# A vision block with product-key experts: float16 turns of places and weight parts, a quarter of the row one-hots on ScalarE, softmax sums and weights on VectorE

## The chip, the cores and the metric

One core of a Trainium2 chip runs the whole program. The metric is the device time in microseconds of one execution; a smaller time is better. Engines are named as in the profile: PE (TensorE matmuls), PEld (its weight loads), DVE (VectorE), ACT (ScalarE), POOL (GpSimd), SP (SyncE, which here only starts DMAs). Times are us unless marked ns. On this kernel, a difference of less than about 0.5% (4.3 us) can't be told from no change.

## The reference, cut to what matters

64 images give 2304 tokens of 256 features. A patch projection, a gated recurrent block and an MLP come first; the change touches none of that. The last part is a product-key mixture of experts over every token, and it is where the change lies:

```python
sim = jnp.einsum('pbnhd,hkpd->pbnhk', q, keys)          # 2 x 8 heads x 64 keys
sx, ix = jax.lax.top_k(sim[0], TOPK)                    # TOPK = 8
sy, iy = jax.lax.top_k(sim[1], TOPK)
all_scores = (sx[..., :, None] + sy[..., None, :]).reshape(b, n, H, TOPK * TOPK)
all_indices = (ix[..., :, None] * NUM_KEYS + iy[..., None, :]).reshape(...)
scores, pk = jax.lax.top_k(all_scores, TOPK)
indices = jnp.take_along_axis(all_indices, pk, axis=-1)  # 64 experts of 4096 for each token
h = gelu_new(jnp.einsum('bnd,bnhkd->bnhk', x, down_embed[indices]))
h = jax.nn.softmax(scores, axis=-1) * h
out = jnp.einsum('bnhk,bnhkd->bnd', h, up_embed[indices])
```

## The kernel before, in words

The first part of the program (to about 266 us) is the patch projection, the recurrent block and the MLP. The second part, the experts, works on 9 blocks i = 0 to 8 of 256 tokens, each of two tiles r = 0 and 1 of 128 tokens (tile T = 2i + r). Instead of gathering rows, it computes all 4096 expert activations for each token and multiplies them by a dense matrix of softmax weights, which is made of one-hots: expert number = 32 a + b, with a in 0..127 and b in 0..31, and for each of a token's 64 picks a row one-hot of a (128 wide) and a column one-hot of b (32 wide) that carries the weight.

For one tile the steps are these:

- PE `sim`: scores for all keys (L1084, L1101). ACT `copy_sims` brings them to SBUF (L776).
- DVE `top_keys`: the 8 best keys of 16 rows (MAX8 L1538), all pair sums (L1540), their indices (L1545), the indices as numbers (L1548, L1549).
- DVE `top_pairs`: the 8 best pairs of each head (L1559, L1563), then the picked key numbers (L1569 to L1582). After L1559 POOL starts `exps_step`: exponentials of the scores (L608, L611). Then POOL `weights`: sum, reciprocal and softmax weight of each pick (L623 to L628).
- DVE `experts`: places a and b of each pick, into `picks` (L1589 to L1593).
- PE `turn_picks`: three float32 transposes (a, b, weight; L1117) bring the picks from the free axis to the partitions. ACT `copy_turned` copies them out of PSUM as float16 pairs, and the weight in float32 as well (L761, L766).
- DVE `hots`: the low half of the weight (L1603), the column one-hots (L1617), the row one-hots `hot_a` (L1618, 64 picks x 128), and the column one-hots times the weight halves (L1622, L1623), in two halves that PE can use one after the other.
- PE `spread`: small matmuls of row and column one-hots (L1131), 4 units u = 0 to 3 of 16 picks. DVE `products` multiplies the result with the activations (L1632, 8 pieces in a ring of 6 buffers), ACT `product_parts` rounds that to float16 (L797), POOL `product_rests` makes the rest (L644), and PE `up` multiplies by the up table (L1144, 96 matmuls for a tile).
- PE `down` makes the activations of the next block in 16 pieces of 12 matmuls (L1015), into two PSUM banks in turn. ACT `gelus` reads each piece (L788) before PE may write the next but one. POOL splits the features of the block after (`split_features`, L636).

Each engine has one instruction stream, written out by hand; engines wait for one another by semaphores only. So the order of the work is the order in the code. In the second half of block i, PE does `spread` of tile 2i + 1 with the first `down` pieces of block i + 1 between the units, more `down` pieces up to number 7, `turn_picks` of tile 2i + 2 (`turn_picks(i + 1, 0, ...)`), the other `down` pieces with two `sim`, and then block i + 1 begins with `spread` of tile 2i + 2, which waits for `hots`. DVE does `products`, `top_keys`, `top_pairs` and `experts` of tile 2i + 3, and `hots` of tile 2i + 2. The transposes wait for `pick_weights_ready` (`s_pk`), which `weights` gives.

Of the kernel before, what the change touches and what calls it, by code (L numbers as in the profile page):

```python
# [15 lines left out]
P = 128  # L16
# [75 lines left out]
def vit_tower_kernel(nc, t):  # L92
    ctx = ExitStack()
    with ctx:
# [10 lines left out]
        ident = sb("ident", [P, P])  # L105
        row_exp = sb("row_exp", [P, PICKS])
        neg_one = sb("neg_one", [P, HEADS])
# [82 lines left out]
        turned_w = carve(PAIRS)  # L190
        at[0] += (PH * NKEYS // 2) - P // 2 - PAIRS
# [54 lines left out]
        iota_row = sb("iota_row", [P, EA], F16)  # L246
# [12 lines left out]
        picks = sb("picks", [P, 2, 3, 2, PICKS])  # L259
        turned = sb("turned", [P, 3, PAIRS, 2], F16)  # L260
        at_a, at_b, wt_hi = turned[:, 0], turned[:, 1], turned[:, 2]
        wt_lo = sb("wt_lo", [P, PAIRS, 2], F16)
# [66 lines left out]

        folded_bias = ps[:, 6:8, :].rearrange("p a b -> p (a b)")  # L330
# [71 lines left out]
        s_b6 = sem("turn_bank_free")  # L402
# [10 lines left out]
        s_vf = sem("turned_free")  # L413
        s_oh = sem("onehots_ready")
# [105 lines left out]
        def _(pool):  # L520
            chain = [0]

            def link(ins):
# [6 lines left out]
                               base=0, pattern=[[-1, P]], channel_multiplier=1).then_inc(s_const, 1)  # L530
            pool.memset(exps[:, :], 1.0)
            pool.memset(row_exp[:, :], float(np.exp(1.0))).then_inc(s_const, 1)
            pool.memset(neg_one[:, :], -1.0)
# [3 lines left out]
            pool.iota(iota_row[:, :], pattern=[[1, EA]], base=0, channel_multiplier=0,  # L537
                      allow_small_or_imprecise_dtypes=True).then_inc(s_const, 1)

            pool.wait_ge(s_const, 5)  # L540
# [61 lines left out]
            chain[0] += HALVES * BPH  # L602

# [10 lines left out]

            def weights(T, r):

                e3 = exps[:, :].rearrange("p (h k) -> p h k", h=HEADS)
                pool.wait_ge(s_e, T + 1)
                if T > 1:
                    pool.wait_ge(s_v, T - 1)  # L620
                by_4 = exps_in[:, 0:HEADS * 4].rearrange("p (h k) -> p h k", h=HEADS)
                by_2 = exps_in[:, HEADS * 4:HEADS * 6].rearrange("p (h k) -> p h k", h=HEADS)
                link(pool.tensor_tensor(by_4, e3[:, :, 0:4], e3[:, :, 4:8], ALU.add))  # L623
                link(pool.tensor_tensor(by_2, by_4[:, :, 0:2], by_4[:, :, 2:4], ALU.add))
                link(pool.tensor_tensor(norm_z[:, :], by_2[:, :, 0], by_2[:, :, 1], ALU.add))
                link(pool.tensor_scalar(norm_z[:, :], norm_z[:, :], 1.0 / W_SCALE, None, ALU.mult))
                link(pool.tensor_tensor(inv_z[:, :], norm_z[:, :], neg_one[:, :], ALU.pow))
                pool.tensor_tensor(picks[:, r, 2, :, :].rearrange("p m (h k) -> p m h k", h=HEADS),  # L628
                                   e3.unsqueeze(1).to_broadcast([P, 2, HEADS, TOPK]),
                                   inv_z[:, :].unsqueeze(1).unsqueeze(3).to_broadcast([P, 2, HEADS, TOPK]),  # L630
                                   ALU.mult).then_inc(s_pk, 1)
# [16 lines left out]
            def block_rests(i, par):  # L648
                product_rests(i, par, 0)
                exps_step(2 * i + 2)  # L650
                weights(2 * i + 2, 0)
# [4 lines left out]
                weights(2 * i + 3, 1)  # L656

            split_features(1, feat_parts[1], 1)
            for T in range(2):
                exps_step(T)  # L660
                weights(T, T)
# [7 lines left out]
        def _(act):  # L669
# [7 lines left out]
            act.wait_ge(s_const, 3)  # L677
# [78 lines left out]
            def copy_turned(T):  # L756

                act.wait_ge(s_v, T + 1)
                for m in range(2):
                    p0 = m * PAIRS  # L760
                    nc.scalar.activation(  # L761
# [980 lines left out]
```

## Time and profile before

| | |
|---|---|
| runs (us) | 855.47, 856.15, 859.69; median 856.15 |
| profiled execution: time, span | 857.7, 855.9 |
| mean granted clock of PE | 0.968 of full speed |
| busy share of the span | PE 92%, PEld 74%, DVE 83%, ACT 41%, POOL 63% |
| chain that ended last | PE 59%, DVE 31%, issue 4%, ACT 2%, POOL 2% |

Busy shares are averages over two very different parts. In the experts' part the profile's strip of 40 slices shows PE at 9 or more tenths in nearly every slice, DVE at 9, POOL at 8 or 9 and ACT between 2 and 7. The chain that ended last says that PE sets the time over most of the program and DVE over a third of it. The execution's time is 1.8 us over its span, which is what lies around the span.

### The profile page before, as it was taken

What the parts mean: (1) busy time and instruction counts of PE and PEld (TensorE: products, weight loads), DVE (VectorE), ACT (ScalarE), POOL (GpSimd) and SP (SyncE); (2) the same over time, 40 slices, a digit from 0 to 9 for tenths busy, and PEclk for the clock granted to TensorE, in tenths of its full rate; (3) what the DMA queues carried; (4) which work ended last, traced back from release to release, by engine and by line L of the source; (5) the groups of instructions that cost most, each with busy time, mean ns of one, the idle gap of its engine ahead of it and who ended that gap; (6) DMA issues with size and microseconds to landing.
All of it is one profiled execution on the core that took longest, in us unless ns stands there. A gap on an engine that the chain in (4) does not pass through costs nothing.

```text
span 855.9 us, 23404 instructions
## 1 busy us (share of the span) xinstructions
PE 789.7 (92%) x9750; PEld 631.3 (74%) x9750; DVE 714.4 (83%) x2364; ACT 350.4 (41%) x572; POOL 536.5 (63%) x350
## 2 busy tenths in 40 slices
PE   7979999989998968875999999999999999999878
PEld 5746777747777846663887887888878878888767
DVE  3866895665898688999999999999999999999880
ACT  1573330363422224631365174453560743534530
POOL 0201521102422109899899898998998989989971
PEclk9999999999999979996999999999999999999989
DMA  9902015900011050000000000000000000000000
GB/s 344 375 16 84 20 38 214 355 26 1 19 38 56 2 209 13 3 2 13 27 3 15 26 10 8 27 14 28 2 15 26 8 9 27 14 16 3 14 15 13
DMA packets 14266, 45.97 MB, mean 54 GB/s; under 512 B 1872, under 2 KB 10704, under 8 KB 12624
## 3 DMA queue, kind: packets, MB, share of 16 engines
q1 hardware_dynamic: 13152, 44.05, 13.5%
q8 instruction: 77, 1.26, 0.6%
q10 hardware_dynamic: 1008, 0.42, 0.2%
q14 instruction: 29, 0.24, 0.1%
HBM read 33.19 MB, written 11.27 MB: 52 GB/s over the span
## 4 chain that ended last, share of the span: by engine, by line
PE 59%; DVE 31%; issue 4%; ACT 2%; POOL 2%; DMA 1%; DVEq 0%
PE ps L1144 21%; PE ps L1015 10%; PE ps L1131 7%; PE ps L946 6%; PE ps L970 5%; DVE arena L1618 4%; PE ps L1101 4%; DVE arena L1347 3%; DVE top_i L1545 3%; DVE arena L1314 2%; DVE arena L1346 2%; DVE top_v L1538 2%; PE ps L1044 2%; DVE pick L1563 1%; DVE arena L1540 1%
## 5 line engine op out<-in xcount | busy, mean ns | idle before, releaser
L1015 PE MATMUL ps<-arena 128*128 128x256 f16 x1728 | 200.9, 276 | 2.7 <-ACT arena L788 2.7
L1144 PE MATMUL ps<-arena 128*128 128x256 f16 x1728 | 200.1, 275 | 1.5 <-DVE arena L1641 1.5
L1015 PEld LDWEIGHTS ps<-arena 128*128 128x128 f16 x1728 | 168.5, 99 | 27.7 <-ACT arena L788 3.9
L1144 PEld LDWEIGHTS ps<-arena 128*128 128x128 f16 x1728 | 166.6, 98 | 26.0 <-issue 3.6
L611 POOL TENSOR_TENSOR exps<-row_exp,exps_in 128x56 f32<-128x56 f32 x18 | 167.0, 9275 | 1.4
L545 POOL TENSOR_TENSOR rstd<-var_eps,neg_half 128x3 f32<-128x3 f32 (+1 forms) x18 | 18.8, 1046 | 187.9 <-DVE var_eps L1308 127.6
L788 ACT ACTIVATE arena<-ps,act_scale 128x512 f32<-128x512 f32 x144 | 98.5, 686 | 83.0 <-PE ps L1015 81.8
L644 POOL TENSOR_TENSOR arena<-arena 128x512 f16<-128x512 f32 x96 | 130.2, 1389 | 0.5 <-ACT arena L797 0.5
L797 ACT ACTIVATE arena<-arena 128x512 f16<-128x512 f32 x96 | 68.6, 776 | 85.8 <-DVE arena L1632 85.3
L970 PE MATMUL ps<-arena 128*128 128x384 f16 x504 | 89.9, 338 | 7.1 <-issue 4.5
L1131 PEld LDWEIGHTS ps<-arena 64*128 64x128 f16 x4608 | 63.4, 94 | 35.1 <-DVE arena L1623 21.0
L1131 PE MATMUL ps<-arena 64*128 64x32 f16 x4608 | 71.0, 174 | 17.1 <-DVE arena L1623 15.0
L970 PEld LDWEIGHTS ps<-arena 128*128 128x128 f16 x504 | 50.0, 101 | 43.6 <-issue 9.5
L1618 DVE TENSOR_TENSOR arena<-iota_row,turned 128x8192 f16<-128x8192 f16 x18 | 80.6, 4478 | 0.6
L1632 DVE SCALAR_TENSOR_TENSOR arena<-arena,prod_scale,ps 128x512 f32<-128x512 f32 x96 | 67.3, 744 | 12.5 <-PE ps L1131 11.9
L986 PE MATMUL ps<-arena 128*128 128x256 f32 x288 | 64.3, 381 | 3.3 <-issue 1.9
L644 POOL TENSOR_TENSOR arena<-ring_more,arena 128x512 f16<-128x512 f32 x48 | 63.1, 1338 | 4.5 <-ACT arena L797 4.5
L776 ACT ACTIVATE arena<-ps,sim_out 128x512 f32<-128x512 f32 x36 | 24.7, 687 | 100.3 <-PE ps L1101 96.0
L986 PEld LDWEIGHTS ps<-arena 128*128 128x128 f32 x288 | 53.9, 190 | 11.7 <-issue 4.7
L1545 DVE FIND_INDEX8 top_i<-top_v,arena 128x8 uint16<-128x64 f32 x288 | 56.3, 214 | 0.0
L1101 PE MATMUL ps<-w_sim,arena 128*128 128x512 f16 x216 | 55.1, 393 | 0.8 <-DVE arena L1515 0.8
L946 PE MATMUL ps<-arena 128*128 128x256 f32 x216 | 50.6, 396 | 3.3 <-issue 3.3
(185 smaller groups left out, 1125.7 us busy)
## 6 DMA issues: line engine op xcount, KB each, us to landing
arena<-in_patches SPq DMA_DIRECT2D x4, 1152.0 KB, 12.4
arena<-in_up SPq DMA_DIRECT2D x1, 4096.0 KB, 27.1
up_parts_dram<-arena SPq DMA_DIRECT2D x1, 4096.0 KB, 11.2
arena<-in_down SPq DMA_DIRECT2D x1, 4096.0 KB, 13.8
arena<-up_parts_dram SPq DMA_DIRECT2D x1, 4096.0 KB, 12.0
arena<-in_patches SPq DMA_DIRECT2D x6, 384.0 KB, 12.2
resid_dram<-arena SPq DMA_DIRECT2D x6, 384.0 KB, 2.3
feat_dram<-arena SPq DMA_DIRECT2D x6, 384.0 KB, 2.8
```

Source lines behind the costliest of these rows:

```text
L611: pool.tensor_tensor(exps[:, :].rearrange("p (h k) -> p h k", h=HEADS)[:, :, 1:TOPK], row_exp[:, 0:HEADS * (TOPK - 1)].rearrange("p (h k) ...
L644: pool.tensor_tensor(act_parts[:, par, :, at:at + 16, 1], ring_slot(i, r, ch), act_parts[:, par, :, at:at + 16, 0], ALU.subtract).then_inc ...
L788: nc.scalar.activation(acts[:, par, 2 * q:2 * q + 2, :], ps[:, q % 2, :].rearrange("p (b n) -> p b n", b=2), ACT.Gelu_apprx_tanh, scale=ac ...
L946: ins = nc.tensor.matmul(row_slot(j), patches[:, k, j, c, :], w_tok[:, c, :], start=(c == 0), stop=(c == KC - 1))
L970: ins = nc.tensor.matmul(out_slot(OUT_USE[kind, k] + n), w[:, v, c, n * P:(n + 1) * P], cols[:, n_c % 2, x, c * BLK:(c + 1) * BLK], start= ...
L986: ins = nc.tensor.matmul(row_slot(j), hidden[:, n, j * P:(j + 1) * P], w_mlp2[:, n, :], start=(n == 0), stop=(n == HC - 1))
L1015: ins = nc.tensor.matmul(ps[:, q % 2, b * GT:(b + 1) * GT], down_parts[:, 2 * q + b, w, c * EA:(c + 1) * EA], parts[:, x, c * GT:(c + 1) * ...
L1101: ins = nc.tensor.matmul(ps[:, 6, :], parts[:, x, c * GT + r * P:c * GT + (r + 1) * P], w_sim[:, w, c, n * 512:(n + 1) * 512], start=(m == ...
L1131: ins = nc.tensor.matmul(ps[:, 2 + u % 2 * 2 + m, p * EB:(p + 1) * EB], hot_a[p0:p0 + PAIRS, tt, :], part[p0:p0 + PAIRS, tt, :], start=(n ...
L1144: ins = nc.tensor.matmul(ps[:, 7, r * DIM:(r + 1) * DIM], act_parts[:, par, b, r * P:(r + 1) * P, x], up_parts[:, b, w, :], start=(b == 0 ...
L1545: ins = V.max_index(top_i[:, h, :], top_v[:, h, :], sims[:, h * NKEYS:(h + 1) * NKEYS])
L1618: V.tensor_tensor(pairwise(hot_a), places_row(EA), of_pick(at_a, EA), ALU.is_equal)
```

## The change

- **Turns.** `picks` is float16 and has four parts instead of three: 32 a, b, and the high and low half of the weight. PE does four float16 transposes per tile against a float16 identity. ACT's two copies of a half are 512 wide instead of 384, the two float32 copies of the weight go, and two copies of 16 columns with the sign turned (`minus_a`) come.
- **Weights.** POOL's `weights` (six instructions per tile) is gone. DVE has a `weights` of five instructions: sum, reciprocal, weight, its high half, its low half. It is called for tile 2i + 2 behind `top_keys` of tile 2i + 3, and for tile 2i + 3 behind `hots` of tile 2i + 2. DVE's L1603 goes, and the two copies L1548 and L1549 become one.
- **Row one-hots of the last unit.** DVE makes them for 48 picks instead of 64 (6144 elements instead of 8192). For the last 16 picks ACT makes them: one Abs per pick, |32 n - 32 a|, and two Relu of 1 - that, over 8 picks each. `spread` of unit 3 waits for them (`last_unit_onehots_ready`).
- Constants: a float16 identity, two index rows; all engines wait for seven constants instead of three or five.

```diff
@@ sizes
-        picks = sb("picks", [P, 2, 3, 2, PICKS])
-        turned = sb("turned", [P, 3, PAIRS, 2], F16)
+        picks = sb("picks", [P, 2, 4, 2, PICKS], F16)
+        pick_w = sb("pick_w", [P, PICKS])
+        turned = sb("turned", [P, 4, PAIRS, 2], F16)
+        turn_bank = ps[:, 6, 0:2 * P].bitcast(F16).rearrange("p (m n) -> p m n", m=4)
@@ ACT
+            def last_unit(T, first, end):
+                act.wait_ge(s_na, 2 * T + 2)
+                if T:
+                    act.wait_ge(s_g, 8 * T)
+                for n in range(first, end):
+                    nc.scalar.activation(hot_a[:, PAIRS - UNIT + n, :], iota_a[:, :], ACT.Abs,
+                                         bias=minus_a[:, n:n + 1]).then_inc(s_far, 1)
+            def last_unit_hots(T, n):
+                act.wait_ge(s_far, UNIT * T + UNIT // 2 * (n + 1))
+                at = PAIRS - UNIT + UNIT // 2 * n
+                part = hot_a[:, at:at + UNIT // 2, :].rearrange("p t n -> p (t n)")
+                nc.scalar.activation(part, part, ACT.Relu, bias=exps[:, 0:1], scale=-1.0).then_inc(s_oha, 1)
-            gelus(1, 1, TURN_FIRST, PRE)
+            for n in range(4):
+                gelus(1, 1, TURN_FIRST + n, TURN_FIRST + n + 1)
+                last_unit(0, 3 * n, 3 * n + 3)
+            gelus(1, 1, TURN_FIRST + 4, PRE)
+            last_unit(0, 12, UNIT)
+            for n in range(2):
+                last_unit_hots(0, n)
...
@@ PE
-                for m in range(3):
-                    ins = nc.tensor.transpose(ps[:, 6, m * P:(m + 1) * P],
-                                              picks[:, r, m, :, :].rearrange("p a b -> p (a b)"), ident[:, :])
+                for m in range(4):
+                    ins = nc.tensor.transpose(turn_bank[:, m, :],
+                                              picks[:, r, m, :, :].rearrange("p a b -> p (a b)"),
+                                              ident_h[:, :])
+                if u == 3:
+                    pe.wait_ge(s_oha, 2 * (2 * i + r) + 2)
@@ DVE
+            def weights(T, r, lk):
+                dve.wait_ge(s_e, T + 1)
+                e3 = exps[:, :].rearrange("p (h k) -> p h k", h=HEADS)
+                lk(V.tensor_reduce(norm_z[:, :], e3, AX_X, ALU.add))
+                lk(V.reciprocal(inv_z[:, :], norm_z[:, :]))
+                lk(V.scalar_tensor_tensor(out=pick_w[:, :].rearrange("p (h k) -> p h k", h=HEADS), in0=e3,
+                                          scalar=W_SCALE,
+                                          in1=inv_z[:, :].unsqueeze(2).to_broadcast([P, HEADS, TOPK]),
+                                          op0=ALU.mult, op1=ALU.mult))
+                w_2 = pick_w[:, :].unsqueeze(1).to_broadcast([P, 2, PICKS])
+                lk(V.tensor_copy(picks[:, r, 2, :, :], w_2))
+                V.tensor_tensor(picks[:, r, 3, :, :], w_2, picks[:, r, 2, :, :], ALU.subtract).then_inc(s_pk, 1)
-                V.tensor_tensor(wt_lo[:, :, :], turned_w.unsqueeze(2).to_broadcast([P, PAIRS, 2]),
-                                wt_hi, ALU.subtract).then_inc(s_vf, 1)
-                V.tensor_tensor(pairwise(hot_a), places_row(EA), of_pick(at_a, EA), ALU.is_equal)
+                V.tensor_tensor(pairwise(hot_a)[:, 0:near], places_row(iota_a, EA)[:, 0:near], of_pick(at_a, EA)[:, 0:near],
+                                ALU.is_equal) \
+                    .then_inc(s_vf, 1)
                 if more:
                     top_keys(T + 3, lk)
+                    weights(T + 2, 0, lk)
                     top_pairs(T + 3, lk)
                     experts(1, lk)
                 final(i, 0)
                 if more:
                     hots(T + 2, lk)
+                    weights(T + 3, 1, lk)
```

On DVE, in the second half of a block, these rows stood between the indices of `top_keys` of tile 2i + 3 and the first steps of `top_pairs`:

```order
L1548 TENSOR_SCALAR top_f<-top_i 128x64 [waits dve_chain]
L1549 CAST top_f<-top_i 128x64
L1559 MAX score<-arena 128x8 [waits exponents_ready]
L1559 MAX score<-arena 128x8 x7
L1224 MEMSET spare 128x1 [waits dve_chain]
```

At the same place there stands now:

```order
L1569 CAST top_f<-top_i 128x128 [waits dve_chain]
L1618 TENSOR_REDUCE norm_z<-exps 128x8 [waits exps_ready]
L1619 RECIPROCAL inv_z<-norm_z 128x8 [waits dve_chain]
L1620 SCALAR_TENSOR_TENSOR pick_w<-exps,inv_z 128x64 [waits dve_chain]
L1625 CAST picks<-pick_w 128x128 [waits dve_chain]
L1626 TENSOR_TENSOR picks<-pick_w,picks 128x128 [waits dve_chain]
L1577 MAX score<-arena 128x8 x8
L1245 MEMSET spare 128x1 [waits dve_chain]
```

The weights of tile 2i + 2, which POOL had finished soon after this half began, are now made here, and the search for pairs of tile 2i + 3 stands behind them.

On ACT, before block 0 (L788 is a gelu of block 1, L797 a product part of tile 0, L761 and L766 the copy of tile 1's turn), the rows were:

```order
L788 ACTIVATE arena<-ps,act_scale 128x512 [waits down_ready] x5
L797 ACTIVATE arena<-arena 128x32x16 [waits spread_multiplied] x4
L761 ACTIVATE turned<-ps 64x384 [waits picks_turned]
L766 ACTIVATE arena<-ps 64x64
```

They are now (L786 is the gelu, L758 an Abs, L766 a Relu, L795 a product part):

```order
L786 ACTIVATE arena<-ps,act_scale 128x512 [waits down_ready]
L758 ACTIVATE arena<-iota_a,arena 128x128 [waits last_unit_places_ready]
L758 ACTIVATE arena<-iota_a,arena 128x128 x2
L786 ACTIVATE arena<-ps,act_scale 128x512 [waits down_ready]
L758 ACTIVATE arena<-iota_a,arena 128x128 [waits last_unit_places_ready]
L758 ACTIVATE arena<-iota_a,arena 128x128 x3
L766 ACTIVATE arena<-arena,exps 128x1024 [waits last_unit_distances_ready] x2
L795 ACTIVATE arena<-arena 128x32x16 [waits spread_multiplied] x4
L744 ACTIVATE arena<-ps 64x16 [waits picks_turned]
L747 ACTIVATE turned<-ps 64x512
```

The last two of five gelus are shown: three Abs stand behind each of the first four, four behind the last, and two Relu ahead of the first product part. In the blocks from i = 1 on the same thirteenth to sixteenth Abs and the Relu stand between and behind the last gelus and score copies of the block; for tile 2i + 1 all of them stand together behind the score copies.

## Rows read from the trace of the kernel before

**Rows 1.** Windows: block 3; us, PE, PEld, DVE, ACT, POOL busy, clock, DMA

```profile
517.71:575.22 57.51, 57.10 (x932) 47.26 (x932) 54.78 (x207) 27.60 (x46) 52.76 (x33) 1.00 0.05 16
```

**Rows 2.** Waits of PE from 460 us to the end: total, times, longest

```profile
PE ps L1131 <- DVE arena L1623: 9.0, 6, 3.8
```

**Rows 3.** Timeline of PE, end of block 3: start, us, what, idle before

```profile
546.29 0.97 PE L1131 MATMUL ps<-arena 64*128 64x32 f16 x64
...
552.29 8.69 PE L1015 MATMUL ps<-arena 128*128 128x256 f16 x78
560.81 0.49 PE L1117 MATMUL ps<-ident,picks 128*128 128x128 f32 x3
...
575.22 0.96 PE L1131 MATMUL ps<-arena 64*128 64x32 f16 x64 [0.41 <-DVE arena L1623]
```

**Rows 4.** Timeline of DVE: before block 0, in block 0, end of block 3

```profile
329.19 0.69 DVE L1540 TENSOR_TENSOR arena<-top_v 128x512 f32<-128x512 f32 x1
...
353.12 1.41 DVE L1632 SCALAR_TENSOR_TENSOR arena<-arena,prod_scale,ps 128x512 f32<-128x512 f32 x2
...
555.88 1.67 DVE L1540 TENSOR_TENSOR arena<-top_v 128x512 f32<-128x512 f32 x1
...
561.08 1.10 DVE L1559 MAX8 score<-arena 128x8 f32<-128x64 f32 x8
...
567.89 0.28 DVE L1603 TENSOR_TENSOR wt_lo<-arena,turned 128x128 f16<-128x128 f32 x1
...
569.35 4.42 DVE L1618 TENSOR_TENSOR arena<-iota_row,turned 128x8192 f16<-128x8192 f16 x1
```

**Rows 5.** Timeline of POOL, second half of block 3

```profile
549.16 0.41 POOL L628 TENSOR_TENSOR picks<-exps,inv_z 128x128 f32<-128x128 f32 x1
549.53 2.54 POOL L644 TENSOR_TENSOR arena<-arena 128x512 f16<-128x512 f32 x2
...
562.75 9.28 POOL L611 TENSOR_TENSOR exps<-row_exp,exps_in 128x56 f32<-128x56 f32 x1
```

**Rows 6.** Groups of DVE by form: count, busy us, mean ns, idle before

```profile
L1593 DVE SCALAR_TENSOR_TENSOR picks<-upper,keys_xy 128x128 f32<-128x128 f16 x18 | 5.1, 285 | 0.0
...
L1549 DVE CAST top_f<-top_i 128x64 f16<-128x64 uint16 x18 | 3.1, 172 | 0.0
```

**Rows 7.** Groups of ACT by form

```profile
L723 ACT ACTIVATE arena<-ps,gate_bias,ring_more 128x384 f32<-128x384 f32 x36 | 23.7, 670 | 11.7 <-PE ps L970 11.4
...
L766 ACT ACTIVATE arena<-ps 64x64 f32<-64x64 f32 x36 | 7.4, 206 | 0.0
L744 ACT ACTIVATE arena<-ps 128x384 f32<-128x384 f32 x12 | 5.8, 486 | 52.7 <-PE ps L893 52.7
L782 ACT ACTIVATE arena<-feat 128x512 f16<-128x512 f32 x9 | 5.5, 618 | 0.3 <-POOL arena L561 0.3
```

**Rows 8.** Timeline of ACT: block 0, and second half of block 3

```profile
349.90 2.75 ACT L797 ACTIVATE arena<-arena 128x512 f16<-128x512 f32 x4 [1.06 <-DVE arena L1632]
...
356.38 1.27 ACT L788 ACTIVATE arena<-ps,act_scale 128x512 f32<-128x512 f32 x2
...
548.25 1.44 ACT L797 ACTIVATE arena<-arena 128x512 f16<-128x512 f32 x2 [11.72 <-DVE arena L1632]
```

**Rows 9.** Timeline of PE: block 0, start of block 1, block 8

```profile
357.13 1.48 PE L1015 MATMUL ps<-arena 128*128 128x256 f16 x12 [1.31 <-ACT arena L788]
...
374.94 1.77 PE L1131 MATMUL ps<-arena 64*128 64x32 f16 x128 [1.79 <-DVE arena L1623]
...
402.69 1.04 PE L1131 MATMUL ps<-arena 64*128 64x32 f16 x64 [4.27 <-DVE arena L1623]
403.66 1.46 PE L1144 MATMUL ps<-arena 128*128 128x256 f16 x6
...
805.21 1.03 PE L1131 MATMUL ps<-arena 64*128 64x32 f16 x64 [3.35 <-DVE arena L1623]
...
824.94 0.98 PE L1131 MATMUL ps<-arena 64*128 64x32 f16 x64 [3.81 <-DVE arena L1623]
```

More of the change, by code:

```diff
@@ L258, in vit_tower_kernel @@
         upper = sb("upper", [P, PICKS], F16)
-        picks = sb("picks", [P, 2, 3, 2, PICKS])
-        turned = sb("turned", [P, 3, PAIRS, 2], F16)
-        at_a, at_b, wt_hi = turned[:, 0], turned[:, 1], turned[:, 2]
-        wt_lo = sb("wt_lo", [P, PAIRS, 2], F16)
+        picks = sb("picks", [P, 2, 4, 2, PICKS], F16)
+        pick_w = sb("pick_w", [P, PICKS])
+        turned = sb("turned", [P, 4, PAIRS, 2], F16)
+        at_a, at_b, wt_hi, wt_lo = [turned[:, m] for m in range(4)]
         ring_more = sb("ring_more", [P, RING_MORE, 512])
@@ L613, in exps_step @@
                                    ALU.pow).then_inc(s_e, 1)
[L615 to L631, printed above, removed]
             def split_features(i, parts, par):
@@ L660, in _ @@
                 exps_step(T)
-                weights(T, T)
             for i in range(NBLK - 1):
@@ L837, in block_of_two @@
                     copy_sims(2 * i + 3, True)
+                for n in range(2):
+                    last_unit(2 * i + 1, n * (UNIT // 2), (n + 1) * (UNIT // 2))
+                    last_unit_hots(2 * i + 1, n)
                 product_parts(i, par, 1, 0, 4)
@@ L850, in block_of_two @@
                     copy_turned(2 * i + 2)
-                    gelus(i + 1, other, GATE if i else MID, LAST_SIM)
+                    if i:
+                        for n in range(4):
+                            gelus(i + 1, other, GATE + n, GATE + n + 1)
+                            last_unit(2 * i + 2, 3 * n, 3 * n + 3)
+                        gelus(i + 1, other, GATE + 4, LAST_SIM)
+                    else:
+                        gelus(i + 1, other, MID, LAST_SIM)
+                        last_unit(2 * i + 2, 0, 12)
                 if i + 2 < NBLK:
@@ L857, in block_of_two @@
                     copy_sims(2 * i + 4, True, 1, 2)
+                if more:
+                    for n in range(2):
+                        last_unit_hots(2 * i + 2, n)
             for i in range(NBLK):
@@ L1078, in bank6_free @@
                 if turns:
-                    pe.wait_ge(s_b6, 2 * turns)
+                    pe.wait_ge(s_tv, 2 * turns)
                 if sim_halves:
@@ L1585, in experts @@
             def experts(r, lk):
-                twice_x, key_y = keys_xy[:, 0, :], keys_xy[:, 1, :]
-                lk(V.tensor_scalar(upper[:, :], key_y, float(EB), None, ALU.is_ge))
-                V.tensor_tensor(picks[:, r, 0, :, :], twice_x.unsqueeze(1).to_broadcast([P, 2, PICKS]),
-                                upper[:, :].unsqueeze(1).to_broadcast([P, 2, PICKS]), ALU.add) \
-                    .then_inc(s_simsf, 1)
-                V.scalar_tensor_tensor(out=picks[:, r, 1, :, :],
-                                       in0=upper[:, :].unsqueeze(1).to_broadcast([P, 2, PICKS]), scalar=-float(EB),
-                                       in1=key_y.unsqueeze(1).to_broadcast([P, 2, PICKS]),
-                                       op0=ALU.mult, op1=ALU.add).then_inc(s_ab, 1)
+                key_x, key_y = keys_xy[:, 0, :], keys_xy[:, 1, :]
@@ new lines, in experts @@
+                lk(V.tensor_scalar(upper[:, :], key_y, float(EB), float(EB), ALU.is_ge, ALU.mult))
+                upper_2 = upper[:, :].unsqueeze(1).to_broadcast([P, 2, PICKS])
+                V.scalar_tensor_tensor(out=picks[:, r, 0, :, :], in0=key_x.unsqueeze(1).to_broadcast([P, 2, PICKS]),
+                                       scalar=2.0 * EB, in1=upper_2, op0=ALU.mult, op1=ALU.add).then_inc(s_simsf, 1)
+                V.tensor_tensor(picks[:, r, 1, :, :], key_y.unsqueeze(1).to_broadcast([P, 2, PICKS]), upper_2,
+                                ALU.subtract).then_inc(s_ab, 1)
@@ L1680, in _ @@
             top_keys(1, lk)
+            weights(0, 0, lk)
             top_pairs(1, lk)
@@ L1683, in _ @@
             hots(0, lk)
+            weights(1, 1, lk)
             for i in range(NBLK):
```

56 lines of the change are left out of this document (28 added, 28 removed).

## The prediction

> **What bounds the kernel now.** I read the strip of 40 slices and the chain first, then windows by block, then who PE waits for, then the stretches around those waits. In the experts' part PE sets the pace: of the 57.51 us of block 3 it works 57.10 [rows 1]. What is left are waits for the one-hots of DVE, which come in six places after 460 us, 9.0 us in all [rows 2]: 0.41 at the end of block 3 [rows 3], 3.35 before block 8 and 3.81 in block 8 [rows 9], so about 0.46 in each of the four others counting that first one ((9.0 - 3.35 - 3.81) / 4, blocks 3 to 6). Blocks 1 and 2 end with no such wait. In the program's first two blocks PE waits 1.31 for a gelu, 1.79 and 4.27 for one-hots [rows 9]. So DVE is a close second, ACT and POOL stand behind. Whatever PE has to wait for anew costs time in full, less these small waits. No DMA is moved or added, and the constants on POOL come in the first microseconds, ahead of any work; I cost them at nothing.
>
> **Turns.** Three float32 transposes take from 560.81 to 561.14 (0.49 with the last one's tail) [rows 3], 0.11 each. A float16 matmul of 256 columns takes 8.69 / 78 = 0.11 [rows 3], so one of 128 columns about 0.055 and four 0.22. Gain 0.11 per turn where PE sets the pace. Bounds: 0 (each transpose costs as before for its half width) to 0.2.
>
> **Row one-hots on DVE.** 4.42 for 64 picks [rows 4]; a quarter less is -1.1. The low half of the weight, 0.28, goes too [rows 4]. So each `hots` is 1.4 shorter.
>
> **Weights on DVE.** Five small instructions, four followed by a wait for their own end. The trace has none of them. The nearest rows are a copy of 64 (0.172) and a two-input operation of 128 (0.285) [rows 6]; so five cost 0.86 to 1.43. I take 1.28 with the gaps, nearer the upper end, since two of them are 128 wide, one is a reciprocal, and each wait adds some 0.04. Over a block DVE loses 2.8 and gains 2.6: nearly nothing. What matters is the place.
>
> **The turn of tile 2i + 2 becomes late.** Its weights are now made behind `top_keys` of tile 2i + 3. In block 3 PE comes to this turn at 560.81 [rows 3]; DVE comes to the place where the weights now stand at 561.08, where the first search of `top_pairs` began [rows 4]. Before, POOL had these weights at 549.57 [rows 5], 11 us early. Behind the turn on PE stand the other `down` pieces, two `sim` and the next `spread`: all of it slips.
>
> How far DVE is at that moment depends on POOL. The pair sums take 0.69 where POOL is not at a product rest, and 1.67 in block 3 [rows 4]. They end at 557.55; the rests began at 549.53 with 1.25 each [rows 5], so one ended at about 557.0, and the sums finished 0.55 behind it: they waited for the rest in flight. The first rest began when `weights` let POOL go (549.57); its input, ACT's first part, was ready at 549.0 [rows 8]. In the new kernel POOL is free then, and the rests begin about 0.65 earlier (0.5, and 0.15 since `hots` no longer holds up the first product); the end that the sums wait for moves with them: 1.67 becomes about 1.0. The Trainium skill (GPSIMD Engine Reference, Specifications) says that POOL's SBUF interface is shared with VectorE, with contention for DVE instructions that have two SBUF inputs; the pair sums agree (0.69 against 1.67). By that rule two of the five weight instructions could wait for POOL as well; no row shows them.
>
> So DVE comes to the place at 560.4, ends the weights at 561.7, and with 0.1 for the signal the turn runs at 561.8, 1.0 late. Blocks 3 to 6: +1.0, less 0.46 of wait that is filled, less 0.11 = +0.43 each, 1.7 in all. Blocks 1 and 2: +0.9 each, 1.8. The turn of tile 2i + 1 isn't late (its weights end 1.3 behind `hots`, and PE reaches it behind two units), so it gives -0.11 seven times: -0.8. The exponentials are in time for both: in block 3 they end at 572.0 [rows 5], the second `weights` would want them near 575. **Blocks 1 to 6: +2.7.** Block 7 ends in the long wait (3.35), so DVE's own chain counts there: -1.4 + 1.28 - 0.65 = **-0.75**. In block 8 only `hots` is left on the chain into the wait of 3.81: -1.4, and +0.2 because POOL's rests start later beside it: **-1.2** (-0.7 to -2).
>
> **Sixteen Abs and two Relu on ACT.** A copy of 64 takes 0.206, of 512 0.618 [rows 7], so one of 128 about 0.265. Two pointer operands add 0.184 to 384 columns (0.670 against 0.486) [rows 7], one 0.09: an Abs is 0.36. Two gelus of 0.686 in 1.27 [rows 8] overlap by 0.10, so one Abs every 0.26 (0.2 to 0.36), a Relu of 1024 every 1.1: 6.4 per tile. In the steady blocks ACT is busy 27.6 of 57.5 [rows 1], and each batch is done before unit 3: for tile 2i + 2 about 2.4 ahead by my count of the instructions between. With three Abs behind a gelu, ACT needs 0.58 + 0.78 = 1.36 a piece, PE 1.31; the late turn covers that. The Trainium skill (ScalarE: Activation LUTs, What ACT_TABLE_LOAD costs) gives 280 ns + 0.833 per element with one pointer operand and 93 of overlap: 387 ns, or one every 0.29. With that the sum would be 0.6 higher, by the step below.
>
> Before block 0 nothing covers it. ACT's last gelu ended at 348.84, and its first product part began at 349.90 [rows 8]. Now the gelus end some 0.4 later (longer copies, 1.36 a piece), then four Abs and two Relu, 3.4: the first part begins at 352.6, 2.7 late. The ring lets DVE's product 7 start only behind POOL's second rest (352.6 + 0.78 + 2 x 1.25 = 355.9), so the products end at 356.6 instead of 354.5 [rows 4], +2.1. Gelu 10 comes 2.8 late (before: 356.38 [rows 8]), so PE waits for it to 359.9 instead of 357.13 [rows 9]: a wait of 3.4. After waits of 3.35 and 4.27 PE ran slow for a while (six matmuls 1.46 [rows 9] where they take 0.66 at 0.11), so I add 1.5, twice the 0.8 that those six lost, because more matmuls follow at once here (0 to 3). PE, which came at 373.15 (374.94 less 1.79), comes at 377.4; DVE, 374.94 + 2.1 - 1.4, is ready at 375.6. Spread of tile 1 starts 2.5 later. From there to block 1 DVE leads (4.27 of wait), its length the same to 0.1; PE's shorter wait there spares 0.6 of the slow stretch. **Start: +1.8** (0 to +4).
>
> **Sum**: 1.8 + 2.7 - 0.75 - 1.2 = +2.55 on the profiled execution's 857.7 (span 855.9 and 1.8 around it): 860.25. That execution lies 1.55 over the median of the runs, 856.15; against that, **858.7**.
>
> **Rivals.**
> *The turn is late in full (0.30).* POOL's rests keep their phase, the pair sums their 1.67: the turn is 1.65 late in blocks 3 to 6 (+2.6), block 7 gains 0.65 less, the start is nearer +3.5. 857.7 + 2.55 + 2.6 + 0.65 + 1.7 = 865.2, less 1.55: 863.7. For it: nothing but a start of 0.65 earlier moves the phase. Against: POOL loses what held it.
> *ACT becomes the wait (0.08).* No overlap, one Abs every 0.36: the step between gelus is 1.66 against 1.31, some 0.5 per block behind the turn, six times, and 1.7 more at the start: 858.7 + 3.0 + 1.7 = 863.4. The Trainium skill's rule (same page, Rules for kernel authors) to use VectorE, not ScalarE, for relu speaks for it: DVE made these one-hots in 1.1. It decides only where ACT is waited for.
> *Faster (0.11).* DVE reaches the weights 1 us or more before 561.08, where this decides: pair sums at 0.69 (-1.0) and five instructions at 0.86 + 0.1 leave the turn 0.25 late. Then blocks 3 to 6 give -0.3 each, blocks 1 and 2 +0.1 each, turns -0.8, block 7 -1.5, block 8 -2, the start -0.5: -5.8, which is 850.4.
>
> **How the numbers follow.** My case 0.51, the rivals as above. Its own range, from the bounds, is 855.5 to 861.5. Holding eight of ten over all cases: 853 to 865.5, which leaves out most of the faster case and the slow one's tail. Within 0.5% (4.3 us) is 851.9 to 860.4: same 0.52, slower 0.37, faster 0.11.
>
> **What would show it.** Right: PE idle of about 1 us before the turn of tile 2i + 2 in blocks 1 to 6, released by DVE's last weight instruction; hardly any wait before `spread` of blocks 2 to 7; pair sums near 1.0 to 1.2; a wait of over 3 for a gelu in block 0; a wait of about 1.7 before block 8 (3.35 less PE's 0.9 and DVE's 0.75). Wrong: no idle at that turn (weights cheaper, or DVE earlier), gelus that PE waits for in every block, or `spread` of unit 3 waiting for ACT.

## The result, and the profile after

The changed kernel took 860.16 us (median of 5 runs, 858.97 to 860.76), the kernel before, beside it on the same chip, 856.69: a ratio of 1.004, with a 95% interval of 1.0026 to 1.0053. It is a little slower, by less than what counts here as a difference. Its profiled execution took 860.16 with a span of 858.4; the span of before was 855.9.

The waits of PE from 402 us to the end, where [rows 2] gave those of before from 460 us (columns: line, what it waited for, us in total, times, longest):

```profile
PE ps L1152 <- DVE arena L1653: 6.4, 3, 2.8
PE ps L1135 <- issue: 4.4, 6, 1.0
PE ps L1165 <- DVE arena L1671: 2.6, 2, 1.9
PE ps L1152 <- issue: 1.5, 6, 0.4
PE ps L1165 <- issue: 1.0, 1, 1.0
PE ps L1033 <- issue: 0.4, 1, 0.4
```

`spread` is now L1152, the turn L1135, `up` L1165, `down` L1033, `sim` L1102 and L1119. The waits for one-hots before `spread` are gone except before block 1 (2.79), before block 8 (1.43) and once in block 8 (2.13). In their place the turn waits six times. The rows of PE, then of DVE, then of POOL at the end of block 3, where [rows 3, 4, 5] are those of before, show for what:

```profile
554.46 8.69 PE L1033 MATMUL ps<-arena 128*128 128x256 f16 x78
564.09 0.38 PE L1135 MATMUL ps<-ident_h,picks 128*128 128x128 f16 x4 [0.94 <-issue]
564.31 8.14 PE L1033 MATMUL ps<-arena 128*128 128x256 f16 x72
...
578.03 0.96 PE L1152 MATMUL ps<-arena 64*128 64x32 f16 x64
```

```profile
549.56 1.41 DVE L1662 SCALAR_TENSOR_TENSOR arena<-arena,prod_scale,ps 128x512 f32<-128x512 f32 x2 [1.39 <-PE ps L1152]
...
558.06 1.18 DVE L1561 TENSOR_TENSOR arena<-top_v 128x512 f32<-128x512 f32 x1
...
562.39 0.39 DVE L1569 CAST top_f<-top_i 128x128 f16<-128x128 uint16 x1
562.70 0.21 DVE L1618 TENSOR_REDUCE norm_z<-exps 128x8 f32<-128x64 f32 x1
562.94 0.20 DVE L1619 RECIPROCAL inv_z<-norm_z 128x8 f32<-128x8 f32 x1
563.18 0.23 DVE L1620 SCALAR_TENSOR_TENSOR pick_w<-exps,inv_z 128x64 f32<-128x64 f32 x1
563.44 0.23 DVE L1625 CAST picks<-pick_w 128x128 f16<-128x128 f32 x1
563.70 0.29 DVE L1626 TENSOR_TENSOR picks<-pick_w,picks 128x128 f16<-128x128 f32 x1
```

```profile
551.20 2.55 POOL L631 TENSOR_TENSOR arena<-arena 128x512 f16<-128x512 f32 x2 [5.96 <-ACT arena L795]
```

The five weight instructions run from 562.70 to 563.99, and the turn starts at 564.09. The profile calls this wait "issue" because it finds no releaser; the last weight instruction ends 0.1 ahead of it in each of these blocks.

The starts of the blocks on PE (first row of `spread`) give the account:

| stretch | before | after | difference | predicted |
|---|---|---|---|---|
| to block 1 | 402.69 | 402.56 | -0.13 | +1.8 |
| blocks 1 to 6 | 345.20 | 349.35 | +4.15 | +2.7 |
| block 7 | 57.32 | 56.78 | -0.54 | -0.75 |
| block 8 to the end | 50.69 | 49.71 | -0.98 | -1.2 |
| span | 855.9 | 858.4 | +2.5 | +2.55 |

That the sum of the spans comes out is luck: two of its terms are off in opposite directions, and 1.27 of the first one's error lies in a part of the program that the change doesn't touch. By the medians of the runs the difference is 3.5, not 2.5.

ACT's rows from 402 us on, with the mean ns of one behind the busy time, where [rows 7] had nothing of the kind:

```profile
L786 ACT ACTIVATE arena<-ps,act_scale 128x512 f32<-128x512 f32 x112 | 76.3, 681 | 19.1 <-PE ps L1033 17.0
L758 ACT ACTIVATE arena<-iota_a,arena 128x128 f16<-128x128 f16 x240 | 75.1, 390 | 0.0
L766 ACT ACTIVATE arena<-arena,exps 128x1024 f16<-128x1024 f16 x31 | 34.8, 1144 | 0.5
```

An Abs takes 390 ns, and three in a row 0.97, so one more costs 0.29; a Relu takes 1.14. The forecast had 0.36 and 0.26. The Trainium skill (ScalarE: Activation LUTs, What ACT_TABLE_LOAD costs) states 280 ns + 0.833 per element and 93 of overlap, from which 387 ns and 0.29 follow as an estimate: the trace agrees with the page, and not with the forecast's estimate from rows of copies.

### The profile page after: what moved, and what is told of

It is laid out like the page before. It is cut to its first block, busy times and chain, and to the rows that moved or that the text cites. A ratio compares the mean times of both kernels' runs of the same rounds, so it can differ in the third digit from the quotient of the medians.

```text
span 858.4 us, 23725 instructions
## 1 busy us (share of the span) xinstructions
PE 783.2 (91%) x9743; PEld 627.6 (73%) x9768; DVE 706.1 (82%) x2418; ACT 468.8 (55%) x896; POOL 434.4 (51%) x243
## 4 chain that ended last, share of the span: by engine, by line
PE 66%; DVE 22%; issue 4%; ACT 4%; POOL 3%; DMA 1%; DVEq 0%; ACTq 0%
PE ps L1165 20%; PE ps L1033 19%; PE ps L1152 6%; PE ps L964 6%; PE ps L1119 5%; PE ps L988 4%; DVE arena L1368 3%; DVE arena L1335 2%; DVE arena L1646 2%; DVE arena L1367 2%; PE ps L1062 2%; DVE row_max L1447 1%; DVE stats L1322 1%; DVE top_i L1566 1%; POOL rstd L552 1%
## 5 line engine op out<-in xcount | busy, mean ns | idle before, releaser
L1033 PE MATMUL ps<-arena 128*128 128x256 f16 x1728 | 201.3, 275 | 5.1 <-ACT arena L786 4.7
L1165 PE MATMUL ps<-arena 128*128 128x256 f16 x1728 | 199.8, 275 | 3.8 <-DVE arena L1671 2.6
L1033 PEld LDWEIGHTS ps<-arena 128*128 128x128 f16 x1728 | 166.4, 99 | 32.2 <-ACT arena L786 7.9
L1165 PEld LDWEIGHTS ps<-arena 128*128 128x128 f16 x1728 | 166.7, 98 | 28.3 <-issue 5.0
L786 ACT ACTIVATE arena<-ps,act_scale 128x512 f32<-128x512 f32 x144 | 97.9, 682 | 53.1 <-PE ps L1033 51.1
L758 ACT ACTIVATE arena<-iota_a,arena 128x128 f16<-128x128 f16 x288 | 90.1, 391 | 0.0
L795 ACT ACTIVATE arena<-arena 128x512 f16<-128x512 f32 x96 | 67.4, 772 | 31.6 <-DVE arena L1662 30.9
L1152 PEld LDWEIGHTS ps<-arena 64*128 64x128 f16 x4608 | 63.4, 93 | 27.1 <-issue 13.7
L1152 PE MATMUL ps<-arena 64*128 64x32 f16 x4608 | 71.0, 174 | 11.0 <-DVE arena L1653 6.7
L1004 PE MATMUL ps<-arena 128*128 128x256 f32 x288 | 64.3, 381 | 3.3 <-issue 1.9
L1646 DVE TENSOR_TENSOR arena<-iota_a,turned 128x6144 f16<-128x6144 f16 x18 | 61.4, 3411 | 0.6
L1119 PE MATMUL ps<-w_sim,arena 128*128 128x512 f16 x216 | 54.3, 389 | 4.3 <-issue 2.3
```

Of the source, the lines that this page charges most:

```text
L758: nc.scalar.activation(hot_a[:, PAIRS - UNIT + n, :], iota_a[:, :], ACT.Abs, bias=minus_a[:, n:n + 1]).then_inc(s_far, 1)
L786: nc.scalar.activation(acts[:, par, 2 * q:2 * q + 2, :], ps[:, q % 2, :].rearrange("p (b n) -> p b n", b=2), ACT.Gelu_apprx_tanh, scale=ac ...
L795: nc.scalar.activation(act_parts[:, par, :, at:at + 16, 0], ring_slot(i, r, ch), ACT.Copy).then_inc(s_hi, 1)
L1004: ins = nc.tensor.matmul(row_slot(j), hidden[:, n, j * P:(j + 1) * P], w_mlp2[:, n, :], start=(n == 0), stop=(n == HC - 1))
L1033: ins = nc.tensor.matmul(ps[:, q % 2, b * GT:(b + 1) * GT], down_parts[:, 2 * q + b, w, c * EA:(c + 1) * EA], parts[:, x, c * GT:(c + 1) * ...
L1119: ins = nc.tensor.matmul(ps[:, 6, :], parts[:, x, c * GT + r * P:c * GT + (r + 1) * P], w_sim[:, w, c, n * 512:(n + 1) * 512], start=(m == ...
```

## The experiments

Three theories were to be told apart: the late turn of tile 2i + 2 costs the time; DVE is the bound, and a wait removed in one place comes back in another; ACT's Abs and Relu cost it. The ratios below are against the kernel before, run beside each, with their 95% intervals.

**Early weights.**

```diff
+                if more:
+                    weights(T + 2, 0, lk)
                 products(i, par, 1)
                 if more:
                     top_keys(T + 3, lk)
-                    weights(T + 2, 0, lk)
```

> The weights of tile 2i+2 stand ahead of the second products instead of behind the searches of tile 2i+3; nothing else moves. Theory (the late turn costs the time): DVE waits 1.39 us for PE at that place in block 3 anyway, so the 1.29 us of weights lie in its idle time, the turn is on time, and PE's waits ahead of it (0.63, 0.94, 0.94, 0.38, 1.02, 0.44, together 4.35) go; the last of them goes into the wait before block 8, which itself loses 1.29 because DVE's chain is shorter. So 3.9 + 1.3 = 5.2 less: about 855, 0.6% under the changed kernel. Rival one (DVE is the bound, and the wait only moves from the turn to the one-hots of the next spread): only the 1.3 of block 7 comes, about 859. Rival two (ACT's Abs and Relu set the pace of the gelus behind the turn): the wait moves to the gelus, 858 to 860, with idle of PE that ACT's gelu ends in every block.

Measured: 856.56, ratio 0.9994 (0.9983 to 1.0005), so about 0.46% under the changed kernel's 1.004, which is 3.9 us. The six waits at the turn are gone. But the gain is 1.3 short, and the rows show where: PE's 12 pieces behind the turn of block 4, and ACT beside them.

```profile
619.95 0.39 PE L1135 MATMUL ps<-ident_h,picks 128*128 128x128 f16 x4
620.17 8.49 PE L1033 MATMUL ps<-arena 128*128 128x256 f16 x72
```

```profile
622.09 0.69 ACT L786 ACTIVATE arena<-ps,act_scale 128x512 f32<-128x512 f32 x1
622.68 0.97 ACT L758 ACTIVATE arena<-iota_a,arena 128x128 f16<-128x128 f16 x3
623.55 0.67 ACT L786 ACTIVATE arena<-ps,act_scale 128x512 f32<-128x512 f32 x1
624.12 0.97 ACT L758 ACTIVATE arena<-iota_a,arena 128x128 f16<-128x128 f16 x3
625.00 0.67 ACT L786 ACTIVATE arena<-ps,act_scale 128x512 f32<-128x512 f32 x1
```

In the kernel before, the same row of block 3, which [rows 3] leaves out, was:

```profile
561.14 8.02 PE L1015 MATMUL ps<-arena 128*128 128x256 f16 x72
```

The 72 matmuls take 8.49, in all six blocks, instead of 8.02; the gelus follow each other every 1.45 while PE makes a piece in 1.31. No wait stands in the list, since each gap is too small to be shown; the row is just longer. So a second wait, ACT's, stood behind the late turn and came forth when that was removed: six times 0.47 = 2.8, of which the changed kernel paid 0.85 already (its rows are 8.14, once 8.27).

**Weights on POOL.** The six instructions of before come back on POOL ahead of the product rests, with two more for the float16 parts; DVE's `weights` goes.

```diff
@@ POOL
                 exps_step(2 * i + 2)
+                weights(2 * i + 2, 0)
...
                 exps_step(2 * i + 3)
+                weights(2 * i + 3, 1)
@@ POOL, in weights, behind the reciprocal
+                link(pool.tensor_tensor(pick_w[:, :].rearrange("p (h k) -> p h k", h=HEADS), e3,
+                                        inv_z[:, :].unsqueeze(2).to_broadcast([P, HEADS, TOPK]), ALU.mult))
+                link(pool.tensor_copy(picks[:, r, 2, :, :], w_2))
+                pool.tensor_tensor(picks[:, r, 3, :, :], w_2, picks[:, r, 2, :, :], ALU.subtract).then_inc(s_pk, 1)
@@ DVE
-                    weights(T + 2, 0, lk)
-                    weights(T + 3, 1, lk)
```

> Softmax sums, reciprocal, weights and their two float16 parts all made by POOL again, ahead of the product rests; float16 turns and ACT's one-hots stay as in the changed kernel. Theory (late turn): the turn's waits of 4.35 us go as in the run with the early weights, and DVE is 2.6 shorter per block, less 0.6 of longer pair sums, so that the wait before block 8 (1.43) goes whole: 5.8 less, about 854.5. Rival one (DVE bound): less still, since DVE's whole 2 us per block would come off: 850 or less. Rival two (ACT's chain): 858 to 860.

Measured: 857.33, ratio 0.9998 (0.9988 to 1.0008). That is 2.8 more than was expected. The turn waits in none of blocks 1 to 7, but the 72 matmuls take 8.49 here too, which the expectation left out, and the turn of block 8 waits 0.75 for POOL. DVE was busy 51.2 us per block (mean of blocks 2 to 4) instead of 53.4 with early weights, and the time was no shorter: DVE is not the bound in blocks 1 to 6.

**Two Abs behind a gelu, early weights.**

```diff
-                        for n in range(4):
-                            gelus(i + 1, other, GATE + n, GATE + n + 1)
-                            last_unit(2 * i + 2, 3 * n, 3 * n + 3)
-                        gelus(i + 1, other, GATE + 4, LAST_SIM)
+                        for n in range(6):
+                            gelus(i + 1, other, GATE + n, GATE + n + 1)
+                            last_unit(2 * i + 2, 2 * n, 2 * n + 2)
```

> Early weights as before, and ACT makes two Abs behind each of six gelus instead of three behind each of four; their number stays. In the run with the early weights alone the 12 pieces behind the turn took 8.49 us instead of 8.02 in all six blocks, because a gelu and three Abs take ACT 1.45 and a piece of PE 1.31. Theory (behind the late turn stands a second wait, ACT's): a gelu and two Abs take about 1.16, the pieces are back at 8.02, six times 0.47 = 2.8 less than with the early weights alone: 853.7, 0.4% under the kernel before. Rival (DVE is next: the one-hots of the next spread come late once PE is faster): less than 1 us, 855.6 or more, with waits before spread.

Measured: 853.65, ratio 0.9959 (0.9944 to 0.9974), as expected. The same two rows of block 4:

```profile
619.95 0.39 PE L1134 MATMUL ps<-ident_h,picks 128*128 128x128 f16 x4
620.18 8.08 PE L1032 MATMUL ps<-arena 128*128 128x256 f16 x72
```

**Two Abs behind a gelu, weights late.** The same diff on the changed kernel itself.

> The changed kernel with two Abs behind each of six gelus; the weights stay in their late place. Theory (the late turn covers most of ACT's delay): the pieces behind the turn took 8.14 here against 8.02, so six times 0.12 = 0.7 less at most, 859.5: the cost of ACT shows only once the turn is on time. Rival (the two costs stand side by side and add): 2.8 less, 857.4.

Measured: 859.51, ratio 1.0038 (1.0024 to 1.0052). So the edit that is worth 2.9 with the turn on time is worth 0.2 to 0.7 behind a late one, which the intervals can't tell from nothing. Two waits in a row on the same engine don't add: the first gives ACT the time to catch up.

**Row one-hots all on DVE.** Abs, Relu and the negated copies go from ACT.

```diff
-                near = PAIRS - UNIT
+                near = PAIRS
...
-                for n in range(2):
-                    last_unit(2 * i + 1, n * (UNIT // 2), (n + 1) * (UNIT // 2))
-                    last_unit_hots(2 * i + 1, n)
```

> All 64 row one-hots made by DVE, no Abs, Relu or negated copy on ACT; weights on DVE and float16 turns as in the changed kernel. Theory (late turn): in blocks 1 to 6 nothing, since DVE's 1.1 more fits in its wait of 1.39 before the second products and in the 1.44 by which the one-hots are early at the next spread; block 7 +1.1, block 8 +1.1; at the start ACT comes 2.2 earlier with the first product part and DVE has 1.1 more three times, about nothing in sum. So about 862.4, 0.25% over the changed kernel. Rival one (DVE bound in every block): +1.1 or 2.2 per block, 870 or more. Rival two (ACT's chain costs the time): 857 or less.

Measured: 864.31, ratio 1.0082 (1.0068 to 1.0095), by the ratios 3.6 over the changed kernel where 2.2 was expected. Counted by stretch from PE's first turn on, it is +0.47 to block 1, +0.68 in blocks 1 to 6, +1.87 in block 7 and +1.02 in block 8. So the sign and the place are right: ACT's share is a gain at the end, where DVE's chain counts (PE waits 2.75 before block 8 instead of 1.43). The 0.68 in blocks 1 to 6 is no more than what PE's unexplained stops, shown below, differ by from profile to profile. Another 1.76 of its span arose ahead of the first turn, in a part that is the same in both.

**The float16 turn alone.** The edits of the two runs above together: weights on POOL, all row one-hots on DVE.

> The float16 turn alone: four float16 transposes and one copy to SBUF of four rows for each turn, weights and their parts on POOL, all row one-hots on DVE. Theory: as the kernel before, less 0.11 for each of some 14 turns that PE's pace holds and less 0.28 of DVE per tile: 0.5 to 2 under it, 855 to 856. Rival one (DVE bound): DVE is 0.28 per tile shorter, 2 to 4 under the kernel before. Rival (POOL's longer weights hold up its product rests by 0.7 and so the pair sums): 0 to 3 over it.

Measured: 861.5, ratio 1.0044 (1.0029 to 1.006): 4.5 over the kernel before by the medians, where the third guess alone had the sign, with 0 to 3. It was not by pair sums, which take as long as before. In four blocks the turn of tile 2i + 1 waits, 2.5 in all, and from block 1 on PE has 3.2 of unexplained stops, shown below, against 0.35 in the kernel before. PE and POOL in block 4:

```profile
580.29 0.83 PE L1150 MATMUL ps<-arena 128*128 128x256 f16 x6
581.61 0.38 PE L1122 MATMUL ps<-ident_h,picks 128*128 128x128 f16 x4 [0.49 <-issue]
```

```profile
580.35 0.29 POOL L637 TENSOR_TENSOR pick_w<-exps,inv_z 128x64 f32<-128x64 f32 x1
580.71 0.29 POOL L640 CAST picks<-pick_w 128x128 f16<-128x128 f32 x1
581.08 0.43 POOL L641 TENSOR_TENSOR picks<-pick_w,picks 128x128 f16<-128x128 f32 x1
```

The parts end at 581.51, the turn starts at 581.61. The rows of the kernel before at the same place, PE and then POOL:

```profile
577.77 0.83 PE L1144 MATMUL ps<-arena 128*128 128x256 f16 x6
578.60 0.52 PE L1117 MATMUL ps<-ident,picks 128*128 128x128 f32 x3
```

```profile
578.09 0.41 POOL L628 TENSOR_TENSOR picks<-exps,inv_z 128x128 f32<-128x128 f32 x1
```

POOL had these weights at 578.50, and the turn stood at 578.60, 0.83 behind the start of the six matmuls. In the changed kernel it follows them by 0.67, so PE already waited 0.16 for POOL here, and the two further instructions (0.8 with their gaps) came on PE's path. This run therefore prices POOL's float16 parts, not the turn; the turn's own price is read from rows, below.

**The first tile's one-hots on DVE**, with early weights and two Abs.

```diff
-                near = PAIRS - UNIT
+                near = PAIRS - UNIT if T else PAIRS
```

> As with early weights and two Abs, and the 64 row one-hots of the very first tile made by DVE; ACT has no Abs, Relu or negated copy for it. Theory: at the start ACT's sixteen Abs and two Relu put off its first product part by 2.3 us, and DVE's chain through tile 1 with it; DVE pays 1.1 in its place, but that lies ahead of a spread that PE reaches later anyway. 1 to 1.7 less than with two Abs: about 852.3. Rival (the start hangs on DVE alone, ACT's delay is hidden): 1.1 more, 854.8.

Measured: 850.49, ratio 0.9934 (0.9918 to 0.995), 3.2 less than with two Abs, where 1 to 1.7 was expected. PE around the gelu wait of block 0, in the changed kernel and here:

```profile
352.46 2.79 PE L1033 MATMUL ps<-arena 128*128 128x256 f16 x24
358.63 1.48 PE L1033 MATMUL ps<-arena 128*128 128x256 f16 x12 [3.37 <-ACT arena L786]
...
374.95 1.76 PE L1152 MATMUL ps<-arena 64*128 64x32 f16 x128 [0.31 <-DVE arena L1653]
```

```profile
351.25 3.34 PE L1027 MATMUL ps<-arena 128*128 128x256 f16 x24
355.64 1.48 PE L1027 MATMUL ps<-arena 128*128 128x256 f16 x12 [1.05 <-ACT arena L787]
```

The wait shrinks from 3.37 to 1.05. From the first turn to `spread` of tile 1 it is 39.26 us, against 40.95 with two Abs alone: the 1.7 expected. The rest of the gain has no shown cause: in the two profiles the first turn stood 2.85 apart (335.46 and 332.61), behind a part in which the programs are alike. Over all profiles except the next one that turn stood between 332.5 and 335.9, and why is open.

**PE's program shifted by 136 instructions.** PE stops now and then inside a run of matmuls that wait for nothing. In the changed kernel, two of these (the rows around the second are the two parts of one unit of 64):

```profile
410.72 3.44 PE L1165 MATMUL ps<-arena 128*128 128x256 f16 x30 [1.03 <-issue]
...
583.23 0.92 PE L1152 MATMUL ps<-arena 64*128 64x32 f16 x60
584.34 0.22 PE L1152 MATMUL ps<-arena 64*128 64x32 f16 x4 [0.20 <-issue]
```

From block 1 on there are eight: at 410.72, 437.19, 494.50, 497.82, 584.34, 671.05, 758.13 and 785.02. Counted in the trace (a weight load and its matmul are two, a recorded wait is one, up to the last load ahead of the stop), they stand at instructions 5568, 6339, 8131, 8384, 11200, 14016, 16832 and 17603. Divided by 256, each leaves 192 or 195, so they lie multiples of 256 apart to within three. The 43 such stops from block 1 on in all eleven profiles leave 192, 193 or 195. With early weights, five of them stand at the very same matmuls. The edit puts fulfilled waits on PE ahead of the first block:

```diff
+                    for _ in range(272):
+                        pe.wait_ge(s_const, 1)
                     pe.wait_ge(s_bias, 2)
```

> As the run before it, with 136 further instructions on PE (waits that are fulfilled already), put where PE waits 5.2 us for DVE before the first block, so that all of PE's instructions behind stand 136 places later; nothing else differs. Theory (PE stops where a run of 256 of its instructions ends, since the next ones come late): its unexplained stops inside the spreads (after 54 matmuls of a unit of tile 3, after 60 in block 4, 63 in block 5, 56 or 57 in block 7) go, and others may come at new places (about the 57th matmul of unit 1 of tile 3, in unit 1 of tile 6 at about 55, at the end of unit 2 of tile 8); 0.5 to 1 us less, 0 to 2 within the uncertainty. Rival (these stops are waits for data at that place): they stay at the same matmuls, and the time is the same.

Measured: 858.08, ratio 1.0016 (1.0006 to 1.0027): 7.6 more. The waits took far longer than the stall that was to hide them:

```profile
301.57 1.47 PE L1113 MATMUL ps<-w_sim,arena 128*128 128x512 f16 x6 [0.84 <-DVE arena L1532]
317.95 0.58 PE L1096 MATMUL ps<-arena 128*128 128x512 bf16 x1 [14.91 <-ACT arena L775]
```

14.91 for 136 is 0.11 each. Its time says nothing on the theory; from the start of block 1 to the end it took 446.4 us, against 448.9 in the run before it. So the same shift was split over three waits that PE has anyway (48, 66 and 22 instructions).

```diff
+                    for _ in range(96):
+                        pe.wait_ge(s_const, 1)
                     pe.wait_ge(s_bias, 2)
...
+                if i == 0:
+                    for _ in range(132):
+                        pe.wait_ge(s_const, 1)
                 if i + 2 < NBLK:
                     sim(i + 2, feat_parts[par], 0, 0)
...
+                if i == 0:
+                    for _ in range(44):
+                        pe.wait_ge(s_const, 1)
```

> The same shift of PE's program by 136 instructions as in the run before it, but the fulfilled waits (0.11 us each there, 15 in all, most of it on the path) are split over three places of block 0 where PE waits anyway: 48 before the 5.2 us for DVE, 66 before the 7.3 us for POOL's part of the features, 22 before the 2.9 us for the one-hots of block 1. Theory (PE's stops lie where a run of 256 of its instructions ends): from the start of block 1 to the end 446.4 us as in the shifted run, against 448.9 without the shift; so 1 to 2.5 under the run with tile 0 on DVE: 848 to 849.5. Rival (the stops are chance or waits for data): 850.5, and the span from block 1 to the end is 449.

Measured: 849.09 (4 runs, 848.83 to 849.48), ratio 0.9901 (0.9883 to 0.992): the fastest of all, 1.4 under the run without the shift by the medians, 2.8 by the ratios. The stops of after are at none of their old matmuls in either shifted run. Those that are left behind block 0 (one of 0.52; two of 0.21 and 0.16) stand at instructions 12227, and 6595 and 12992, which leave 195, 195 and 192 again; none came at the three places that the expectation named. From the start of block 1 to the end it is 448.2 us, where 446.4 was expected, so nearer the rival's 449. In this run PE did block 1's first pieces at a granted clock of 0.50 (1.2 GHz), behind a wait of 4.24, and block 1 takes 58.9 instead of 58.2 without the shift. Blocks 1 to 6 take 342.8, 341.9 in the first shifted run and 343.7 without a shift. So the place of the stops is shown; that the next instructions come late there is the reading that fits, not shown by itself, and the gain in time is near what the runs can tell.

## Why the prediction came out as it did

**The late turn** was the right step. The weights took 1.29 (1.28 predicted), pair sums 1.18 in block 3 (1.0 predicted). Counted from the first `spread` unit of tile 2i + 1 (546.29 before, 548.51 after), POOL's first rest there starts 0.55 earlier than before (0.65 predicted) and the pair sums end 0.53 earlier: they moved with the rests, as the step said. The turn waited 0.63, nothing, 0.94, 0.94, 0.38 and 1.02 in blocks 1 to 6: 3.9 where some 5.8 was predicted. The run with early weights shows that it is these waits that cost. The waits for one-hots that were there before (1.83 in blocks 3 to 6) were filled, as the step said.

**Blocks 1 to 6, +4.15 instead of +2.7.** The turn's waits less the ones filled make +2.1. Stops of PE without a cause in the program came to 2.5 in them against 0.35 in the profile of before: another +2.1. The prediction had no such term. A single stop differs from run to run (1.03 at 410.72 here, none at that matmul with early weights), but their sum does not go away: blocks 1 to 6 have 1.1 to 2.5 of them in the seven other profiles without a shift, and 0.5 and 0.4 with PE's program shifted. So most of this came with the places at which the changed PE program puts them, as far as one profile of each kernel can tell. From row start to row start, which also counts the overlap lost at each wait, the +4.15 is +2.95 of waits, +2.45 of stops, +0.85 of ACT and -1.95 of turns, to 0.15. The stops and the waits are not independent: in block 2, two stops of 0.62 in all stand ahead of a turn that then waits for nothing.

**Turns.** From the turn's start to the next matmul it is 0.22 (564.09 to 564.31) instead of 0.33 [rows 3]: the 0.11 predicted for tile 2i + 2. The turn of tile 2i + 1 gave 0.29 in blocks 3 to 6, not 0.11, since a wait of 0.16 for POOL's weights went with it, which is too small for the list of before. The sum also counts seven of these turns in blocks 1 to 6, which have six.

**The start, -0.13 instead of +1.8.** The gelu wait was 3.37 (3.4 predicted). Two things differ. The 1.5 for a slow clock behind that wait didn't come: the granted clock there is 1.00 (2.4 GHz; rows at the end), and 12 matmuls take 1.48 as in [rows 9]. And the profile reached its first turn 1.27 earlier than before (334.00 against 335.27), in a part that the change doesn't touch. From the first turn to `spread` of tile 1 the change costs 1.28, where +2.5 was predicted with those 1.5 in it; without them the prediction's own numbers give +1.0. The last runs of the study show that this cost was real: with the first tile's one-hots on DVE it goes.

**Blocks 7 and 8** gave -0.54 and -0.98 (-0.75 and -1.2 predicted); the wait before block 8 is 1.43 (1.7 predicted). The run with all one-hots on DVE, which loses 1.87 and 1.02 in these two blocks, shows that this gain is ACT's share of the one-hots.

**The rivals.** The turn late in full did not come: POOL's first rest of tile 2i + 1 waits for ACT now, as the step had it. ACT as the wait was priced with 1.66 a piece and came out at 1.45; it was there, but covered by the turn, and showed itself only in the run with early weights. That the late turn covers it, which the prediction says in one sentence, is what the pair of runs with two Abs shows. The faster case failed on both of its conditions: the five instructions took 1.29, not 0.86, and the pair sums behind the second products 0.85 to 1.27, not 0.69.

## What to carry to other kernels

When work moves to another engine, look up not its length but the moment at which that engine comes to it, and who waits then: 1.29 us of weights per block cost nothing ahead of a place at which DVE waits 1.39 anyway, and 3.9 us over the whole run behind it. When a wait on the busiest engine is removed and the gain is short, look for rows that have grown instead of listed waits: here the next bound hid in gaps of 0.1 that no list shows. Spread small additions to a second engine so that its step stays under that of the engine it feeds (two Abs, 1.16, against 1.31; three, 1.45, are too many).

## What the runs showed of the hardware

- PE stops for 0.16 to 1.24 us at places that lie multiples of 256 instructions apart in its program, to within three, mostly in or just behind `spread`, whose 64 matmuls pass in 0.9 us. The places come from one set in kernels with the same PE program, and are others when the program is shifted; not every place of the set has a stop. The Trainium skill (Runtime: NRT & Kernel Launch, Instruction fetch mechanics) says that instructions are fetched in blocks of 256 and that crossing into the next costs little, mostly hidden. The distance agrees with the page. So does "mostly": in the changed kernel 8 of the 58 such places from block 1 on have a stop in the list, but these eight came to 2.9 us. That fetching is what PE waits for there, no run shows.
- A wait on PE that is fulfilled already took 0.11 us (136 instructions, of two such waits each, in 14.91).
- A wait of 3.37 in block 0 left the granted clock at 1.00 (2.4 GHz); behind the 10.04 before the turn of block 0 it was 0.50 (1.2 GHz), and behind the 2.79 before block 1 it stood at 0.92 for the next 2.4 us and at 0.50 in the 2 us after those. The rows of these stretches (stretch and its length; busy us of PE, PEld, DVE, ACT and POOL with their instructions; granted clock of PE; DMA share and GB/s):

```profile
358.60:360.20 1.60, 1.52 (x13) 1.33 (x15) 1.60 (x14) 0.60 (x2) 1.60 (x2) 1.00 0.00 0
390.00:393.40 3.40, 3.17 (x17) 2.39 (x19) 3.29 (x28) 1.53 (x5) 2.19 (x2) 0.50 0.01 2
402.50:405.00 2.50, 2.44 (x130) 2.15 (x132) 2.33 (x9) 0.42 (x1) 0.00 (x0) 0.92 0.02 7
405.00:407.00 2.00, 2.00 (x30) 1.39 (x23) 2.00 (x5) 1.26 (x2) 0.41 (x1) 0.50 0.00 0
```
